# An RWKV-style layer in 8 cores: both quantised weights pass through one staging room, fc rounded into the ring during chunk 0, proj staged behind it

### What does this kernel compute?

```python
xn = layernorm(x)                                # no weights
xk, xv, xr = mixes of xn and xn shifted by one row
k, v, r = xk @ Wk.T, xv @ Wv.T, xr @ Wr.T        # 1024 x 1024 each
s = (sigmoid(r) * wkv(k, v)) @ Wo.T              # wkv: recurrence over time, per channel

def fake_quant(w):                               # scale needs the maximum of the whole matrix
    scale = max(abs(w)) / 127
    return clip(round(w / scale), -128, 127) * scale
def lin(x, W, b, A, B):
    return x @ fake_quant(W).T + b + 2 * (x @ A.T) @ B.T     # rank 16

h = gelu(lin(xn, W_fc, ...))                     # W_fc 4096 x 1024
g = silu(lin(h, W_proj, ...))                    # W_proj 1024 x 4096
return x + s * g
```

### What was edited?

Both weights still pass through the same room, but chunk 0 is worked through meanwhile. When the maximum of fc is known, each fc slab is rounded straight into a ring slot of chunk 0 and stored to memory from that slot; k and v are cast into the ring once and are stored from it too, in place of separate casts from memory to memory. In the places that fc leaves, 20 of the 32 blocks of proj are staged; the other 12 pass through a small buffer (`transit`) for their maximum alone. Of those, ten blocks are fetched again into free buffers (`fetch_pair`) for the rounding. Chunk 0's recurrence runs between the roundings of fc and the maxima of proj. proj is rounded at the end of chunk 0's recurrence, with three of the eight output groups multiplied as it goes (`project_first`). The buffers are laid out anew for that, the host orders the blocks of fc and proj, and the bias of proj is split on VectorE. Chunks 1 to 15 keep their order.

The diff, cut to its core (empty lines left out):

```diff
 def slab_fc(i, fb):
-    return NSLAB * i + 8 + 6 * (fb // 4) + fb % 4
+    return NSLAB * i + 8 + 6 * (fb // 4) + fb % 4 + (2 if i == 0 else 0)
 def slab_k(i, db):
-    return NSLAB * i + 8 + 6 * db + 4
+    return NSLAB * i + 8 + 6 * db + (0 if i == 0 else 4)
 def slab_v(i, db):
-    return NSLAB * i + 8 + 6 * db + 5
+    return slab_k(i, db) + 1
 def is_cast(n):
-    return n < 8 or (n < NSLAB and (n - 8) % 6 >= 4)
+    return n < 8 or (n < NSLAB and (n - 8) % 6 < 2)
...
+        def place(n, count=1):
+            return stg[:, n * 1024:(n + count) * 1024]
+        transit = xg[:, 0:2048]
+        ring_f = ring[:, :].bitcast(F32)
+        pairs = ([place(8 + 2 * j, 2) for j in range(8)] + [place(4, 2), place(6, 2)]
+                 + [ring_f[:, 0:2048], ring_f[:, 2048:4096], xk[:, :].bitcast(F32),
+                    xv[:, :].bitcast(F32), terms_f, transit])
...
+                def project_first():
+                    for g in range(3):
+                        open_a(use_pj(0, g))
+                    for fb in range(FB):
+                        if fb % 2 == 0:
+                            e.wait_ge(v_qd, fb // 2 + 1)
+                        for g in range(3):
+                            tb, half = g // 2, g % 2
+                            o = fb * 1024 + half * 512
+                            e.matmul(bank_a(use_pj(0, g)),
+                                     h[:, fb * 512 + tb * 128:fb * 512 + (tb + 1) * 128],
+                                     wpj[:, o:o + 512], start=(fb == 0), stop=False)
...
+                receive(0)
+                e.wait_ge(q_a, 16 * 10)
+                middle(0)
+                key_value(0, 0)
+                magnitude(0)
+                expand(0, 0)
+                for db in range(1, 8):
+                    key_value(0, db)
+                    expand(0, db)
+                middle2(0)
+                magnitude(1)
+                project_first()
+                for g in range(3):
+                    project_end(0, g)
+                for g in range(3):
+                    output(0, g)
+                for g in range(3, 8):
+                    project(0, g)
+                    project_end(0, g)
+                    output(0, g)
+                for i in range(1, NCH):
...
+                def largest(s, at, count):
+                    e.tensor_reduce(pm[:, s:s + 1], place(at, count), AX.X, ALU.max,
+                                    apply_absolute_value=True).then_inc(v_pm, 1)
+                def largest_fc(s):
+                    e.wait_ge(q_stg[s], 16)
+                    largest(s, 4 * s, 4)
+                def largest_proj(s):
+                    e.wait_ge(q_pj[s - 1], 16)
+                    if s == 1:
+                        largest(13 + s, 4, 2)
+                    else:
+                        largest(13 + s, 3 * s, 3)
+                def largest_transit(t):
+                    e.wait_ge(q_tr, 16 * (t + 1))
+                    e.tensor_reduce(pm[:, 8 + t:9 + t], transit, AX.X, ALU.max,
+                                    apply_absolute_value=True).then_inc(v_tr, 1)
...
+                def round_fc(fb):
+                    n = slab_fc(0, fb)
+                    e.wait_ge(a_fq, fb + 1)
+                    e.wait_ge(pe_w, n - RING + 1)
+                    e.wait_ge(q_st[n % RING], 16 * (n // RING))
+                    e.tensor_scalar(slot(n), place(FC_AT[fb]), MAGIC, 127.0,
+                                    ALU.subtract, ALU.min).then_inc(v_fq, 1)
+                def round_proj(j):
+                    if 10 <= j < 15:
+                        e.wait_ge(q_rr[j - 10], 16)
+                    if j in ALONE:
+                        e.tensor_scalar(pairs[j], pairs[j], scl[:, 4:5], MAGIC,
+                                        ALU.mult, ALU.add).then_inc(v_q1, 1)
+                        e.wait_ge(v_q1, ALONE.index(j) + 1)
+                    else:
+                        e.wait_ge(a_q, j + 1 - sum(1 for a in ALONE if a < j))
+                    if j > 0:
+                        e.wait_ge(v_qd, j)
+                    e.tensor_scalar(wpj[:, j * 2048:(j + 1) * 2048],
+                                    first[:, :] if j == 0 else pairs[j], MAGIC, 127.0,
+                                    ALU.subtract, ALU.min).then_inc(v_qd, 1)
...
+                largest_fc(1)
+                largest_fc(2)
                 for cb in range(CB):
-                    mix_key_value(cb)
-                for i in range(NCH):
...
+                scale(0)
+                e.memset(car[:, :], 0.0).then_inc(v_car, 1)
+                for s in range(8):
+                    wkv_front(0, s)
+                    if s == 0:
+                        for fb in range(4):
+                            round_fc(fb)
+                    if s > 0:
+                        wkv_tail(0, s - 1)
+                    wkv_back(0, s)
+                    if s == 3:
+                        normalise(1, 0)
+                        normalise(1, 1)
+                        previous(1)
+                    if s == 6:
+                        normalise(1, 2)
+                        normalise(1, 3)
+                    if s < 7:
+                        for fb in range(4 * s + 4, 4 * s + 8):
+                            round_fc(fb)
+                    if s < 6:
+                        largest_transit(s)
+                    if s >= 2:
+                        largest_proj(s - 1)
+                    if s == 1:
+                        stats(1, 0)
+                        stats(1, 1)
+                    if s == 4:
+                        stats(1, 2)
+                        stats(1, 3)
+                wkv_tail(0, 7)
+                largest_proj(7)
+                scale(1)
+                split_bias()
+                for j in range(16):
+                    round_proj(j)
+                for g in range(8):
+                    final(0, g)
+                    if 1 <= g <= 4:
+                        mix(1, 2 * g - 2)
+                        mix(1, 2 * g - 1)
...
+                def quotient_fc(fb):
+                    part = place(FC_AT[fb])
+                    e.activation(out=part, in_=part, func=AF.Identity, scale=scl[:, 1:2],
+                                 bias=cst[:, 1:2]).then_inc(a_fq, 1)
+                for db in range(8):
+                    sigmoid(0, db)
+                e.wait_ge(v_sc, 1)
+                for fb in range(4):
+                    quotient_fc(fb)
+                middle(0)
+                terms(0, 0)
+                for fb in range(4, 8):
+                    quotient_fc(fb)
+                for db in range(8):
+                    if db > 0:
+                        inverse(0, db - 1)
+                        terms(0, db)
+                    if db == 2 or db == 5:
+                        deviation(1, db // 3)
+                    for fb in range(4 * db, 4 * db + 4):
+                        gelu(0, fb)
+                    if db < 6:
+                        for fb in range(4 * db + 8, 4 * db + 12):
+                            quotient_fc(fb)
+                inverse(0, 7)
+                e.wait_ge(v_sc, 2)
+                e.wait_ge(v_rw, 8)
+                for j in range(16):
+                    if 10 <= j < 15:
+                        e.wait_ge(q_rr[j - 10], 16)
+                    if j not in ALONE:
+                        e.activation(out=first[:, :] if j == 0 else pairs[j], in_=pairs[j], func=AF.Identity,
+                                     scale=scl[:, 4:5], bias=cst[:, 1:2]).then_inc(a_q, 1)
+                middle2(0)
+                for g in range(8):
+                    gate(0, g)
+                for i in range(1, NCH):
...
+                def cast_slab(n, src, row):
+                    if n >= RING:
+                        e.wait_ge(pe_w, n - RING + 1)
+                        e.wait_ge(q_st[n % RING], 16 * (n // RING))
+                    e.dma_start(out=slot(n), in_=src[row * 128:(row + 1) * 128, :]
+                                ).then_inc(q_cs[n % RING], 16)
+                def fetch_pair(j):
+                    n = 2 * j
+                    e.dma_start(out=pairs[j].rearrange("p (i c) -> p i c", i=2),
+                                in_=w_wpj[n * 128:(n + 2) * 128, :].rearrange(
+                                    "(i p) c -> p i c", p=128)).then_inc(q_rr[j - 10], 16)
+                for db in range(8):
+                    cast_slab(slab_r(0, db), w_wr, db)
...
+                e.wait_ge(pe_w, slab_k(0, 7) + 1)
+                fetch_pair(12)
+                e.wait_ge(pe_w, slab_v(0, 7) + 1)
+                fetch_pair(13)
+                for s in range(4):
+                    e.wait_ge(q_st[s], 16 * (NSLAB // RING))
+                fetch_pair(10)
+                e.wait_ge(pe_w, NSLAB)
+                for s in range(4, 8):
+                    e.wait_ge(q_st[s], 16 * (NSLAB // RING))
+                fetch_pair(11)
+                e.wait_ge(v_den, 8)
+                e.wait_ge(v_p, 8)
```

(215 more changed lines are left out.)

249 lines of the change are left out of this document (89 added, 160 removed).

### Where does the old version spend its time?

One profiled execution on the slowest core, in us unless ns is written; L12 is line 12 of the kernel. 1 busy time (PEld: TensorE's weight loads), 2 busy tenths in 40 slices (PEclk: granted clock), 3 DMA queues, 4 the chain that ended last, 5 costly groups with the idle time before them and its releaser, 6 DMA issues.

```text
span 3077.9 us, 42600 instructions; the slowest of 8 cores (3064.4 to 3077.9 us)
## 1 busy us (share of the span) xinstructions
PE 2818.0 (92%) x13606; PEld 1244.8 (40%) x13606; DVE 1967.1 (64%) x2791; ACT 1399.9 (45%) x1830; POOL 53.9 (2%) x81
## 2 busy tenths in 40 slices
PE   0017899999999999999999999999999999999999
PEld 0003344444444444444444444444444444444444
DVE  5567648667584856758484866758485775748382
ACT  0444417264462716355371726446271635537171
POOL 0013100000000000000000000000000000000000
PEclk9999999999999999999999999999999999999999
DMA  8848835353444625353453535344452535344341
GB/s 256 257 127 154 174 98 152 96 162 93 141 132 116 166 81 161 93 154 100 134 147 101 152 92 161 92 142 129 117 164 84 161 93 155 96 138 130 103 124 45
DMA packets 267933, 405.40 MB, mean 132 GB/s; under 512 B 97858, under 2 KB 97987, under 8 KB 267332
## 3 DMA queue, kind: packets, MB, share of 16 engines
q1 hardware_dynamic: 261700, 387.20, 44.0%
q0 software_dynamic: 6016, 15.48, 3.7%
HBM read 360.33 MB, written 48.23 MB: 133 GB/s over the span
## 4 chain that ended last, share of the span: by engine, by line
PE 67%; DVE 13%; issue 6%; DMA 5%; SPq 4%; ACT 3%; POOL 1%; DVEq 1%; ACTq 0%; POOLq 0%
PE PA L316 27%; PE PA L297 16%; PE PV L352 7%; PE PA L256 7%; PE PK L256 4%; PE PV L256 3%; DVE ext L509 2%; DMA ring<-wfc_s 2%; DVE ext L536 2%; SPq L861 1%; SPq L855 1%; SPq L881 1%; DVE den L531 1%; DMA stg<-w_wfc 1%; DVE xr L533 1%
## 5 line engine op out<-in xcount | busy, mean ns | idle before, releaser
L297 PE MATMUL PA<-xn_ct,ring 128*128 128x512 bf16 x4096 | 914.1, 381 | 30.9 <-DMA ring<-wfc_s 29.9
L316 PE MATMUL PA<-wpj,h 128*128 128x512 bf16 x4096 | 905.1, 379 | 8.5 <-ACT h L741 8.5
L297 PEld LDWEIGHTS PA<-xn_ct,ring 128*128 128x128 bf16 x4096 | 400.9, 98 | 524.7 <-issue 50.5
L316 PEld LDWEIGHTS PA<-wpj,h 128*128 128x128 bf16 x4096 | 398.4, 98 | 498.1 <-issue 21.8
L699 ACT ACTIVATE gt<-PA,scl 128x512 f32<-128x512 f32 x128 | 86.3, 687 | 785.4 <-PE PA L325 751.5
L741 ACT ACTIVATE h<-PA,vec,scl 128x512 bf16<-128x512 f32 x512 | 356.7, 777 | 1.6
L509 DVE TENSOR_TENSOR_SCAN ext<-vw,ext,PK 128x512 f32<-128x512 f32 x128 | 164.0, 1281 | 299.9 <-PE PK L256 279.5
L741 ACT ACT_TABLE_LOAD x128 | 164.2, 1283 | 283.9 <-PE PA L303 283.1
L564 DVE TENSOR_TENSOR gt<-gt,PV 128x512 f32<-128x512 f32 x128 | 87.8, 686 | 274.4 <-PE PV L352 211.8
L256 PE MATMUL PA<-xr,ring 128*128 128x512 bf16 x1024 | 226.5, 382 | 23.4 <-DVE xr L468 23.4
L256 PE MATMUL PK<-xk,ring 128*128 128x512 bf16 x1024 | 243.3, 380 | 0.6 <-DMA ring<-w_wk 0.6
(11 more groups left out here) (97 smaller groups left out, 2343.3 us busy)
## 6 DMA issues: line engine op xcount, KB each, us to landing
ring<-wfc_s SPq DMA_DIRECT2D x512, 256.0 KB, 2.8
xld<-xd SPq DMA_DIRECT2D x64, 512.0 KB, 5.7
xres<-xd SPq DMA_DIRECT2D x128, 256.0 KB, 3.2
y<-xres SPq DMA_DIRECT2D x128, 256.0 KB, 3.3
ring<-wr_s SPq DMA_DIRECT2D x120, 256.0 KB, 7.4
ring<-wk_s SPq DMA_DIRECT2D x120, 256.0 KB, 2.7
ring<-wv_s SPq DMA_DIRECT2D x120, 256.0 KB, 2.7
stg<-w_wfc SPq DMA_DIRECT2D x8, 2048.0 KB, 27.7
```

Source lines behind the costliest of these rows:

```text
L297: t = e.matmul(p, w[:, cb * 128:(cb + 1) * 128], xn_ct[:, o:o + 512], start=(cb == 0), stop=False)
L316: e.matmul(p, h[:, fb * 512 + tb * 128:fb * 512 + (tb + 1) * 128], wpj[:, o:o + 512], start=(fb == 0), stop=False)
```

### How fast was the old version?

| what | value |
|---|---|
| time, median of 3 runs | 3076.72 us (3073.61 to 3076.91) |
| the profiled execution's own time | 3079.46 us |
| its span, slowest core | 3077.9 us |
| busy in the span | PE 2818.0 us (92%), DVE 1967.1 us (64%), ACT 1399.9 us (45%) |
| chunk 1, from 441.20 to 616.30 us | PE busy 174.76, DVE 114.94, ACT 83.25 us; DMA share 0.47 |
| 50 to 100, 100 to 150, 150 to 200 us | PE busy 0.92, 0.00, 5.17 us; DMA share 0.66, 1.00, 0.66 |
| 200 to 250, 250 to 300, 300 to 350 us | PE busy 25.91, 40.37, 33.91 us; DMA share 0.37, 1.02, 0.92 |
| DVE before 440 us: 16 maxima (L584), 32 roundings (L610) | 70.2 us, 39.2 us |
| longest wait of PE for the ring in chunk 0 | 8.50 us, 29.9 us in all, for `ring<-wfc_s` |

### What did the forecast say?

TensorE bounds from chunk 1 on; before it, fc's scale at 100 us, 185 us of rounds and proj's 28, 8 and 50 us start chunk 1 near 375 us, 66 us sooner. Less a few for waits, 61 us off: 3016 us, 2985 to 3048.

### Faster or slower?

New time over old: 0.9784, so faster.

The changed kernel takes 3012.15 us (median; 3010.49 to 3012.24) against 3076.51 us, a ratio of 0.9784 with a 95% interval of 0.9771 to 0.9797. The profiled execution took 3012.07 us, its slowest core's span is 3010.5 us.

The account below looks back on a forecast made before the run.

Parts of the forecast that it names:

- Where the change acts: Before chunk 1: its start moves from 441.2 to near 375 us; later chunks, 175.1 us each on TensorE, stay unchanged.
- The scale of fc at 100 us: Start of the kernel: fc's maximum at about 77 us, then 23 us of VectorE mixes, gives fc's scale at 100 us.
- these casts, with 16 us: During loading: the cast of r now runs beside it, about 16 us, judged from seven such casts.
- Eight rounds of 185 us in all: Chunk 0 after fc's scale: VectorE work and queue traffic together take 185 us, so proj's scale is there at 288 us.
- VectorE's work: In the eight rounds: recurrence, fc rounding, proj maxima and next chunk's statistics take VectorE about 143 us.
- the queues: In the eight rounds: about 45 MB of DMA traffic takes 150 to 160 us.
- the two hindering each other: In the eight rounds: VectorE and the queues slow each other, so 185 us was taken.
- The way to slower: Slot refill waits for stores behind 2.5 MB: 40 us rounds, chunk 1 near 510 us, time 3145 us; slower had chance 0.07.
- From proj's scale to chunk 1, 87 us: End of chunk 0: rounding proj 28 us, about 8 us for late Wo, then 50 us for the rest.

### Why was the prediction right?

The main cause: TensorE, VectorE and ScalarE do chunk 0's products and recurrence while proj is read and measured, which before came first with TensorE nearly idle (busy for 6 us from 50 to 200 us). With all of the change but the saved traffic (the old second casts of r, k and v put back) the kernel took 3022 to 3023 us against 3071 us; with the overlap taken out of the changed kernel (proj staged behind chunk 0's eight rounds, the same bytes moved) 3041 us came out, where the changed kernel takes 3007 to 3012 us. The second part is the traffic: with r, k and v stored from the ring alone, the kernel before fell to 3037 to 3041 us. The two share a part, so 49 and 32 us make 64 together, not 81. The right number was in part luck: two stages were off by some 10 us each, in opposite directions.

Point by point:

- **Where the change acts.** The prediction was that only the time until chunk 1 starts moves, from 441.2 to some 375 us. It starts at 376.1 us, and from there on both kernels take the same (2636.7 and 2634.4 us). 3016 us were forecast, 3012.15 measured.
- **The scale of fc at 100 us.** The sum was 77 us, when the maximum of fc was known before, and 23 us of mixes on VectorE. The scale was there at 110 us. The mixes took 22 us (59.2 to 81.5 us), but they began late: VectorE waited 23.3 us for the second half of x, against 11.3 us in the kernel before. That half stands behind the first loads of fc in both kernels. The casts of r now run beside it: from 5 to 32 us the queue of the casts took 54.2% of the engines' time and the plain queue moved 3.85 MB, where it was 15.8% and 6.80 MB before. That they are the cause was not tried. The forecast named these casts, with 16 us, and put nothing for them into its sum; the term was mis-sized by some 10 us.
- **Eight rounds of 185 us in all.** They took 173.5 us, from the maximum of fc to that of proj. VectorE's work was right (143 us forecast, 139.4 measured), the queues a little lower (0.83 of 173 us are 144 us, forecast 150 to 160) for fewer bytes (38 MB, forecast 45). The allowance for the two hindering each other was too wide: 42 us above VectorE's work, where 34 us came out. By luck the error cancels the one above. Two slips lie in the forecast's sums: 46.8% of 440 us are 206 us, not 286, and the 150 to 160 us fit the 206; 100 and 185 us are 285, not 288.
- **What the hindrance was.** The prediction left it unnamed in the likely case. Its varying part was the store of the k and v slabs: each landed some 15 us after its issue behind 2.5 MB of staging, and the slot could not be refilled sooner. VectorE waited for these stores for 6.4 to 18.0 us on the eight cores; without this wait the rounds are 155 or 156 us on all of them. With these stores put ahead of the staging, the eight rounds shrank from 170.0 to 161.5 us on one chip, the store landed in 6.9 us, and the kernel took 2998 us. The steady part, some 16 us between VectorE's 139.4 us of work and the 156, is short waits for the other engines (the longest 3.1 us) and gaps between its instructions.
- **The way to slower.** It was this same mechanism, the slot that waits for a store behind 2.5 MB, with rounds of 40 us and a time of 3145 us. The rounds lasted 21 to 24 us where stores set them. Most of a landing was hidden: a k store issued at 131.3 us released the rounding at 149.2 us, and VectorE stood waiting for it in only 6.9 us of that.
- **From proj's scale to chunk 1, 87 us.** It took 92 us. The rounding took 30 us (forecast 28), Wo came 8.1 us late (forecast 8), and 52 us followed (forecast 50). Multiplying three of proj's eight groups during its rounding is worth 10.5 us of the stretch (measured with these groups put behind the rounding), not the 21 us of their work, since Wo, which comes late, would have hidden the rest.
- **What was not priced.** That the second casts were gone was not counted as a gain, though the old order could have had it too. The trace of before showed it: 29.9 us of waiting for fc slabs in chunk 0 while the casts filled the queues. With the casts gone from the kernel before, its eight groups of fc in chunk 0 took 92.4 instead of 126.8 us. A forecast by new stage times alone gave the right time and no answer to which part earns it.

On the place in the queue the Trainium skill, page "DMA: Bandwidth & Descriptors", section "Queues, rings and completion order", states that on one DMA engine the descriptors of a queue are consumed in ring order. The trace agrees: a store landed in 15.5 us behind the staging, and in 6.9 us ahead of it.

### What carries over to other kernels?

When weights must be measured as a whole before use, the second weight's reading and measuring can run beside the first chunk's compute; the gain here was the smaller stretch of the two, less what they take from each other on VectorE and in the queues (130 and 74 us became 173). Before such a rebuilding, try the cheap half alone: storing a slab from the place where it was cast, in place of a second cast from memory to memory, gave half of the gain with a few lines (32 of 64 us alone, 15 us once the overlap is there). To find what paces a stretch, take the waits for data off it on every core: here 155 to 159 us were left each time, though the rounds ranged from 158 to 185 us. And where a buffer is refilled only after a small store, put that store ahead of the large loads of its queue.

### What did the runs show of the hardware that was not expected?

- The waits for data came with slower matmuls. With the second casts gone from the kernel before, TensorE's waits for fc slabs fell by 24.7 us (29.9 to 5.2 us), and chunk 0's groups by 34.4 us; for the same products TensorE was busy for 96.0 us at a granted clock of 0.91, then for 87.1 us at 1.00. In the kernel before, the granted clock was 0.90 and 0.86 from 250 to 350 us, between the levels of 1.2 and 2.4 GHz, and eight matmuls behind a wait of 3.44 us took 3.17 us, not 1.89; without the casts it was 1.00 there. In the variant with proj staged behind the rounds, TensorE did nothing for 73.7 us and the granted clock of that stretch was 0.50, the level of 1.2 GHz. Behind 31.05 us of waiting (proj multiplied only when all of it is rounded), 32 matmuls took 9.01 us instead of 7.07.
- The casts from memory to memory were dear: beside chunk 0's groups the cast queue's packets held the engines for 91 us for 12.59 MB (68.7% of 132 us), without these casts for 38 us for 6.30 MB (40.1% of 95 us), while the k and v stores that replaced them went with the plain loads, 4.45 MB more in 47 us against 34 us.
